# Adapter's up projection and the transposition of the keys ahead of the first transposition of probabilities

**Profiler page.** One profiled execution on the slowest core, in us unless ns is written; L12 is line 12 of the kernel. 1 busy time (PEld: TensorE's weight loads), 2 busy tenths in 40 slices (PEclk: granted clock), 3 DMA queues, 4 the chain that ended last, 5 costly groups with the idle time before them and its releaser, 6 DMA issues.

```text
span 2793.1 us, 36667 instructions
## 1 busy us (share of the span) xinstructions
PE 2680.1 (96%) x13265; PEld 2062.3 (74%) x13296; DVE 1227.4 (44%) x2035; ACT 1028.6 (37%) x1915; POOL 709.3 (25%) x698
## 2 busy tenths in 40 slices
PE   4899999999999979999999998999999999999998
PEld 3666677676677757777777776888888888888887
DVE  4743444434444457766777774322222222222222
ACT  3122222222222156666666664433232323333221
POOL 1111121211112244444444432212121121121112
PEclk7999999999999989999999998999999999999999
DMA  6456666566663221121111113212212121121221
GB/s 250 111 141 164 166 163 164 140 170 162 162 158 72 92 90 57 57 75 56 56 56 66 65 65 117 76 50 68 67 55 72 61 69 65 57 76 45 88 71 46
DMA packets 293235, 268.33 MB, mean 96 GB/s; under 512 B 210352, under 2 KB 210352, under 8 KB 291184
## 3 DMA queue, kind: packets, MB, share of 16 engines
q1 hardware_dynamic: 292704, 265.82, 33.1%
q10 hardware_dynamic: 400, 0.72, 0.1%
HBM read 207.57 MB, written 42.14 MB: 89 GB/s over the span
## 4 chain that ended last, share of the span: by engine, by line
PE 76%; issue 10%; POOL 5%; DVE 3%; DMA 3%; ACT 2%; SPq 0%; POOLq 0%; DVEq 0%; ACTq 0%
PE bank L135 22%; PE bank L137 22%; PE bank L136 22%; PE bank L691 4%; PE bank L679 2%; POOL b_prob L868 2%; PE bank L1104 2%; POOL b_x_bu L878 1%; DMA c_d_raw<-in_out_t 1%; PE bank L1179 1%; POOL b_x L893 1%; PE bank L1601 1%; DMA a_hq_t<-a_h_q 0%; PE bank L669 0%; PE bank L1142 0%
## 5 line engine op out<-in xcount | busy, mean ns | idle before, releaser
L135 PE MATMUL bank<-a_up_hi,a_h_hi 128*128 128x512 f32 x1024 | 416.7, 407 | 8.2 <-DVE a_h_lo L541 3.7
L135 PE MATMUL bank<-c_u_hi,c_w_hi 128*128 128x512 f32 x1024 | 403.7, 394 | 0.0
L137 PE MATMUL bank<-a_up_hi,a_h_lo 128*128 128x512 f32 x1024 | 402.1, 393 | 0.0
L137 PE MATMUL bank<-c_u_hi,c_w_lo 128*128 128x512 f32 x1024 | 401.2, 392 | 0.0
L136 PE MATMUL bank<-c_u_lo,c_w_hi 128*128 128x512 f32 x1024 | 401.1, 392 | 0.0
L136 PE MATMUL bank<-a_up_lo,a_h_hi 128*128 128x512 f32 x1024 | 400.9, 392 | 0.0
L1502 DVE TENSOR_TENSOR c_prod<-bank,c_prod 128x512 f32<-128x512 f32 x128 | 88.5, 692 | 642.3 <-PE bank L137 642.3
L1384 POOL TENSOR_TENSOR c_d_lo<-c_d_raw,c_d_hi 128x512 fp32r<-128x512 f32 x128 | 164.6, 1286 | 780.0 <-ACT c_d_hi L1428 780.0
L523 DVE TENSOR_TENSOR a_hidden<-bank,a_hidden 128x512 f32<-128x512 f32 x128 | 88.4, 691 | 472.5 <-PE bank L137 472.5
L135 PEld LDWEIGHTS bank<-a_up_hi,a_h_hi 128*128 128x128 f32 x1024 | 193.6, 189 | 102.9 <-issue 53.7
L395 ACT ACTIVATE a_hidden<-bank 128x512 f32<-128x512 f32 x128 | 76.5, 597 | 439.2 <-PE bank L137 427.9
(11 more groups left out here) (188 smaller groups left out, 4574.2 us busy)
## 6 DMA issues: line engine op xcount, KB each, us to landing
a_ring<-in_gen_t SPq DMA_DIRECT2D x128, 512.0 KB, 4.6
c_d_raw<-in_out_t SPq DMA_DIRECT2D x128, 256.0 KB, 2.9
gen_dram<-a_stage SPq DMA_DIRECT2D x128, 128.0 KB, 5.0
a_x<-in_x SPq DMA_DIRECT2D x32, 256.0 KB, 4.3
a_raw_up_raw<-in_up_t SPq DMA_DIRECT2D x4, 2048.0 KB, 19.3
x_dram<-a_x SPq DMA_DIRECT2D x32, 256.0 KB, 3.0
b_first_adapter<-gen_dram SPq DMA_DIRECT2D x16, 512.0 KB, 3.8
b_adapter<-gen_dram SPq DMA_DIRECT2D x16, 512.0 KB, 3.8
```

The lines of the kernel that those rows point to most:

```text
L135: nc.tensor.matmul(out, a[0], b[0], start=first, stop=False)
L137: return nc.tensor.matmul(out, a[1], b[0], start=False, stop=last)
```

**Timings so far.**

| | before |
|---|---|
| median of 3 executions | 2794.6 us (2794.39 to 2796.1) |
| profiled execution, its time | 2794.95 us |
| its span | 2793.1 us |
| TensorE matmul busy | 2680.1 us (96%) |
| VectorE busy | 1227.4 us (44%) |
| ScalarE busy | 1028.6 us (37%) |
| GpSimd busy | 709.3 us (25%) |
| in 1300 to 1400 us (phase of attention): TensorE, VectorE, ScalarE, GpSimd busy | 95.61, 70.36, 63.85, 45.31 us |
| granted TensorE clock in that stretch | 1.00 |

**Reference program.**

```python
# adapter: Wd_b and Wu_b are this sequence's own weights
down = relu(einsum('bld,bnd->bln', x, Wd_b) + bd)
x = x + einsum('bln,bdn->bld', down, Wu_b) + bu
# attention
u = gamma * rmsnorm(x) + beta
q, k, v = (split(u @ w.T) for w in (W_q, W_k, W_v))
attn = softmax(scale * einsum('bnqd,bnkd->bnqk', q, k), axis=-1)
o = einsum('bnqk,bnkd->bnqd', attn, v)
x = x + a_alpha * (merge(o) @ W_o.T)
```

**Modification.** On TensorE the transposition of chunk 0 of the probabilities goes behind the up projection and the transposition of the keys. On ScalarE the copy of the first quarter of the transposed keys goes ahead of the copy of the transposed probabilities. No instruction is added, removed or resized, and no wait is changed.

```diff
@@ scalar, body(t) @@
                 nc.scalar.activation(k_s[:, :], b_k[:, :], ACT.Copy).then_inc(s["k"], 1)
+            key_hi(t, 0)
             prob_out(v, 0)
-            key_hi(t, 0)
             if n.exists:
                 wait(act, s["x2"], n, 1, 1)
@@ tensor, body(t) @@
                 project(1, t, (ada_hi, ada_lo), b_k, s["k_ps"])
-            prob_transpose(v, 0)
             if n.exists:
                 wait(pe, s["down"], n, 1, 1)
                 nc.tensor.matmul(b_row[:, :], down[:, :], adapter[n.slot(2)][:, D:2 * D], start=True, stop=True)\
                     .then_inc(s["up_ps"], 1)
             if t.exists:
                 wait(pe, s["k"], t, 1, 1)
                 wait(pe, s["q_lo"], t, 1, 1)
                 transpose4(k_s[:, :], b_qkt, s["kt_ps"])
+            prob_transpose(v, 0)
             scores(v, 2)
```

**Effect.** New time over old: 0.9932, so faster.

| | before | after |
|---|---|---|
| median, taken together (4 runs each) | 2794.49 us (2788.82 to 2796.1) | 2774.96 us (2771.46 to 2776.8) |
| profiled execution, its time and its span | 2794.95, 2793.1 us | 2775.35, 2773.5 us |
| TensorE busy in 1120 to 1560 us | 426.90 of 440 us | 440.00 of 440 us |
| VectorE, ScalarE, GpSimd busy there | 309.71, 276.61, 199.65 us | 321.16, 285.89, 205.60 us |
| up projection of tile 1 and of tile 31, start | 1006.7, 1648.8 us | 1004.9, 1627.2 us |

The ratio is 0.9932, interval 0.9918 to 0.9947: 19.5 us faster. From the up projection of tile 1 to that of tile 31 the span lost 19.8 us (642.1 to 622.3); the profiled spans differ by 19.6 us. So the whole gain lies in the steady part of the attention phase. The granted TensorE clock is 0.983 over both spans, so the clock has no part in it.

What follows compares the result with a forecast made beforehand. TensorE was taken to set the pace in attention, stalling in nearly every tile for GpSimd's normalization of chunk 0. Removing 26.6 us of waits, less some 3 us, gains about 24 us: 2771 us, range 2761 to 2784.

Steps and rivals of the forecast that it cites:

- Normalization comes a fixed time after the output projection: Attention, GpSimd: the adapter's DMA (2.95 us) follows the residual, then base addition (2.42 us) and chunk 0's normalization (1.03 us).
- The up projection and the keys, some 1.25 us together, cover the stall: Attention, TensorE: up projection (0.86 us) and keys' transposition (about 0.4 us) fill the mean 0.92 us wait in most tiles.
- ScalarE may return 0.1 to 0.2 us a tile: Attention, ScalarE: the probabilities' copy, now between first keys' copy and next tile's norm, may cost 0.1 to 0.2 us.
- The strongest way to no gain: Longer ScalarE queue delays the normed input's transposition 0.9 us in each of 30 tiles: 2797 us; slower had chance 0.03.
- 26.6 us, less some 3 us: Attention, TensorE: the matmuls' 29 recorded waits for normalization, 26.6 us, less some 3 us, give about 24 us gain.

**Why the prediction was right, and which term was off.**

**The main cause.** TensorE waited once in nearly every tile for GpSimd's normalization of the first chunk of probabilities, 17.5 us in 25 waits; the change gives it work of its own for that time, and none of these waits is left. The period of a tile fell from 21.40 to 20.74 us, 19.8 us over 30 tiles, and the time fell by 19.5 us, from 2794.49 to 2774.96 us. The granted clock was 0.983 in both. That the wait is the cause is shown from the other side: the kernel before with TensorE's order untouched, but with GpSimd's addition to the adapter put behind the normalization, took 2771.18 us beside 2786.26 us of the kernel before (ratio 0.994). Both remedies together took 2773.90 us, no more gain than one. The Trainium skill, "Perfetto Trace Analysis", section "Optimization Strategies", advises to optimize the engines that block the critical path when the matmul engine waits for them. The run with GpSimd's two steps exchanged agrees (2771.18 beside 2786.26 us); the change shows another way, which leaves GpSimd as slow as it was.

**"Normalization comes a fixed time after the output projection": right.** From the start of that projection's last matmul to the end of the normalization the trace has 11.35 us before (1314.00 to 1325.35) and 11.12 us after (1302.92 to 1314.04). Over 27 tiles of each trace the medians are 11.24 and 11.28 us, with single tiles from 10.8 to 12.3 us. The other side of this loop is TensorE's work from the transposition of the probabilities to the last matmul of the next output projection. Timeline of PE before, then after:

```profile
1303.73 0.66 PE L1104 MATMUL bank<-keep_ident,b_prob 128*128 128x128 f32 x4 [1.33 <-POOL b_prob L868]
...
1314.00 0.40 PE L137 MATMUL bank<-b_wt_hi,b_o_lo 128*128 128x512 f32 x1
...
1293.97 0.60 PE L1104 MATMUL bank<-keep_ident,b_prob 128*128 128x128 f32 x4
...
1302.92 0.41 PE L137 MATMUL bank<-b_wt_hi,b_o_lo 128*128 128x512 f32 x1
```

It fell from 10.27 to 8.95 us, since the up projection and the keys now stand ahead of the transposition. Before, the loop took 21.62 us (11.35 and 10.27) in this tile and set the pace. After, it would need 20.07 us (11.12 and 8.95), less than the period of 20.74 us, and TensorE itself sets the pace: in 1120 to 1560 us it is busy 440.00 of 440 us, 426.90 before.

**"The up projection and the keys, some 1.25 us together, cover the stall": right, but the first was enough.** In the changed kernel the two hold TensorE for 1.34 us from start to start (1313.52 to 1314.86). The stall was smaller than the 0.92 us that the prediction took as its mean: the 25 waits for chunk 0 are 17.5 us, 0.70 us each. With the up projection alone ahead of the transposition the kernel took 2770.81 us beside 2786.26 us; the full change, run later beside 2786.94 us, took 2772.95 us. The keys' part adds nothing that can be measured. It leaves the normalization 0.82 us of slack instead of 0.25 us, which nobody uses.

**"ScalarE may return 0.1 to 0.2 us a tile": too large, and the weight of this part was not seen.** In the changed kernel TensorE's matmuls wait for the normed input of the next tile 0.5 us in the whole span, as before. The transposition ahead of it holds TensorE 0.54 us from start to start (1318.75 to 1319.29) instead of 0.48 us (1330.67 to 1331.15), so about 0.05 us a tile comes back, an estimate from one tile of each trace. Nor is ScalarE's queue longer, as the prediction has it: in both orders the two copies stand ahead of the norm. But it matters which of them is first. With TensorE's part alone and ScalarE's old order the kernel took 2787.06 us beside 2786.26 us of the kernel before (ratio 1.0001, 0.9991 to 1.001): the probabilities come behind the keys, ScalarE waits 1.18 us for them where it waits 0.75 us for the keys in the changed kernel, and TensorE then waits for the normed input, 11.9 us in 31 waits. That this time equals that of the kernel before is chance: the one waits for the normed input, the other for the normalization. The strongest way to no gain, the normed input coming late, is thus a real one. The exchange of two lines on ScalarE is what closes it, and only moving the keys had opened it: with the up projection alone moved and ScalarE's order as before, the wait for the normed input is 0.5 us.

**"26.6 us, less some 3 us": this term was mis-sized.** The prediction took all 29 recorded waits as waits for chunk 0. But the source line normalizes all four chunks. Of the 26.6 us, 8.8 us are three waits for chunks 3, 1 and 3 behind 1654 us, where the pipeline drains; the changed kernel has 9.0 us in the same three. Another 0.3 us is a wait for chunk 2, and it stayed. Within reach were 17.5 us in 25 waits for chunk 0, and all of them went. The predicted gain of 23.6 us was so 4 us too large, and the forecast of 2771 us lies just below the measured spread of 2771.46 to 2776.8 us, while its range of 2761 to 2784 us holds the median.

That it came so near is partly luck: 17.5 us less 3 us would have been 14.5 us, and the 30 tiles lost 19.8 us. A wait cost more than its recorded idle time. Timeline of PE before:

```profile
1324.10 0.39 PE L136 MATMUL bank<-b_wt_lo,b_ada_hi 128*128 128x512 f32 x1
1324.33 0.39 PE L137 MATMUL bank<-b_wt_hi,b_ada_lo 128*128 128x512 f32 x1
1325.41 0.66 PE L1104 MATMUL bank<-keep_ident,b_prob 128*128 128x128 f32 x4 [0.69 <-POOL b_prob L868]
```

The first two start 0.23 us apart, the third 1.08 us later: 0.85 us are lost, where the record has 0.69 us of idle time. At 0.16 us more in each of 25 waits this is another 4 us, an estimate from this one tile; with 0.05 us returned in each of 30 tiles the sum is about 20 us, near the 19.8 us that the 30 tiles lost.

**How much the change is worth depends on the transfer.** On another occasion the kernel before took 2786.94 us and the changed kernel 2772.95 us, and the gain was 14.0 us (ratio 0.9951, 0.9937 to 0.9965). In a trace of that occasion the adapter's transfers took 3.6 and 3.7 us instead of 3.8 us, the wait was 21.0 us instead of 26.6 us, and the period 21.23 us instead of 21.40 us. The changed kernel hardly moved, whatever its transfers took: its period was 20.74 us where they took 3.9 and 3.8 us, and 20.70 us where they took 3.5 and 3.7 us. That the transfer makes this difference fits the loop, but it was seen and not set by an experiment, and 5.8 us of the difference between the two traces lie outside the stretch and stay open.

**What to carry to other kernels.**

Before a wait's total is entered as a gain, cut it by stretch and by what is waited for: here one source line held the waits for four chunks, and only those for the first, 17.5 of 26.6 us, could go. When one engine's order is changed, walk through the queues of the engines that consume what it makes. ScalarE, which takes its items in program order, waited for the item now made last though the other was ready earlier, and that cost the whole gain until its order was changed alike. The smallest move that covered the wait was enough here; the second piece only brought a new order to keep.

**What the hardware showed beside that.**

A wait of the weight loads is mostly no loss here. Waits of PEld in the kernel after, 1120 to 1560 us: us in total, times, longest.

```profile
PEld bank L1104 <- ACT b_k_s L959: 13.8, 21, 0.7
PEld bank L1142 <- issue: 11.3, 42, 0.4
PEld bank L135 <- issue: 8.3, 42, 0.2
PEld bank L1104 <- ACT b_x_n L972: 3.7, 21, 0.2
```

Once in each tile the load waits up to 0.7 us for the keys' copy, but the matmuls have no idle time in that stretch: in the tile shown above the copy ends at 1314.32, and the record of the up projection runs from 1313.52 to 1314.54. The wait isn't quite free. The keys' transposition holds TensorE 0.48 us from start to start there (1314.38 to 1314.86), where in the kernel with the up projection alone moved the probabilities' transposition in that place takes 0.44 us (1312.77 to 1313.21). So the matmul records' idle time came nearer to this gain (17.5 us gone, 19.8 us shorter) than the waits of the weight loads, 40.0 us before.
